# Keys and values from a folded weight, a narrower router matmul, and the second routing in other slots of the attention

## The chip, the cores and the metric

The kernel runs on one core of a Trainium2 chip. TensorE is called PE here, VectorE DVE, ScalarE ACT, GpSimd POOL and SyncE SP. The metric is the device time of one execution in microseconds (us), the median of three runs.

## The reference, cut to what matters

The input x has 16 sequences of 256 tokens with 128 numbers each, all in fp32. A mixture of experts (8 experts, 2 chosen for each token), then attention with 16 heads of 64, then the same mixture again:

```python
def ffn(x, centroids, Wp, bp, W1, b1, W2, b2):
    x_hyper = project_to_ball(x @ Wp + bp)      # scaled down where its norm is over 0.95
    c_proj  = project_to_ball(centroids)
    ...  # hyperbolic distance of x_hyper to the 8 centroids, from |x_hyper|^2, |c|^2 and the dot
    top_v, top_i = top_k(-dist, 2); top_w = softmax(top_v)
    h = gelu(x @ W1[e] + b1[e]); y = h @ W2[e] + b2[e]   # summed over the two experts by top_w

def attn(x, w_kv_down, w_kv_up, w_q, w_out):    # [128,128], [128,2048], [128,1024], [1024,128]
    latent_kv = x @ w_kv_down
    k, v = split(latent_kv @ w_kv_up)
    q = x @ w_q
    att = softmax(causal(q @ k.T * 64 ** -0.5))
    return (att @ v) @ w_out

x = x + 0.5 * ffn(layernorm(x))
x = x + attn(layernorm(x))
x = x + 0.5 * ffn(layernorm(x))
```

## The kernel before, in words

The program of each engine is written out by hand, with semaphores between engines. Tokens lie in 32 tiles of 128. Five stages follow each other:

1. First routing, four groups of 8 tiles. `group_moments`, `group_scale` and `group_experts` on DVE, `normalize`, `turned` and `squares` on ACT, `turn`, `route` and `positions` on PE. `route` does two matmuls a tile (L607 and L608): the normalized tokens times `router_w` (128 columns of the projection, 8 of dots with centroids), and a one-row matmul that adds the bias `router_b`. PE counts how many tokens went to each expert in `positions` (L615 to L617); it stands behind the `route` of the next group. DVE turns the counts into addresses in a list, and POOL writes the records of each tile with two indirect DMAs (`scatter`, L492). After the last group `owners` tells which expert owns each of the 23 blocks of 512 records. Meanwhile the expert weights are split into a high and a low part (`split_hi`, `split_lo`) and stored to DRAM, and those of the attention are split too (`split_att`).
2. First experts (`moe(0)`), 23 blocks, PE in three passes of high and low parts. SP loads the weights of four blocks ahead in `load_blocks`, once `owners` is done (L408), then waits until every list is written (L412), then loads the records. The results are written by POOL (L500) and added back.
3. Attention, one slot for each pair of heads, 128 pairs, 8 pairs to a sequence. PE in a slot i: scores of pair i+2 (L766), probabilities times values of i (L781), output of i-1 (L792), queries and keys of i+4 (L695 to L697), transposes of the probabilities of i+1 (L815). DVE takes the maximum (L1571), moves the context (L1579), inverts the sums (L1605) and moves half the transposed probabilities (L1615); ACT does the exponentials (L1020), the other half (L1032) and the queries and keys (L1041); POOL multiplies the probabilities by the inverted sums (L542). In some slots of each block of eight PE also turns the next sequence (`turn_tokens`, L704), multiplies it by the down projection (`latents`, three passes), computes values from the latents (`values`), and routes an earlier sequence for stage 5 (`turn_two`, `route_two`: L630, L637, L638). The constants at L305 to L310 set these slots.
4. Second routing. DVE's work on a group is cut into nine pieces (`group_piece`) and four places (`place_piece`), one a slot, in the slots after the group's last sequence is routed. The groups have 8, 8, 8, 4 and 4 tiles. POOL has the square roots (L520, L526, L531) and the scatters in its queue. The last group and much of the one before it come after the last pair.
5. Second experts (`moe(1)`), and the output.

Within one engine the instructions run in order, so what stands ahead in its queue delays what follows.

## Time and profile before

| What | us |
|---|---|
| median of the runs (lowest to highest) | 1146.92 (1146.75 to 1147.99) |
| the profiled execution's own time | 1146.57 |
| its span | 1144.8 |
| PE busy in the span | 934.9 (82%) |
| DVE busy | 805.6 (70%) |
| ACT busy | 681.6 (60%) |
| POOL busy | 571.3 (50%) |
| first routing, until PE's first expert work | 0 to 163 |
| first experts | 163 to 338 |
| attention | 338 to 898, its last slots to 908 |
| end of the second routing | 908 to 964 |
| second experts and output | 964 to 1145 |

The spans of the stages are read from PE's timeline. In a row of a timeline the first number is the start in us from the span's start, the second the duration; a row can stand for several equal instructions (x8), and the bracket at its end is the time that the engine stood idle before it and what ended that. Matmuls are pipelined, so the distance between starts tells their price, not the duration.

### The profile page before, as it was taken

The page shows a single profiled execution, that of the slowest core. Times are in us where ns is not written, and L with a number is a line of the kernel's source. Part 1 is how long each engine was busy: PE and PEld are TensorE (multiplying, and loading weights), DVE is VectorE, ACT ScalarE, POOL GpSimd, SP SyncE. Part 2 cuts the span into 40 slices and gives each one's busy share as a digit, 9 for nine tenths or more (in the row PEclk, how much of TensorE's full clock was granted, in tenths as well). Part 3 has the DMA queues.
Part 4 walks back from the last instruction along what each step waited for, and adds up shares of the span by engine and source line. Part 5 has one row for each costly group of instructions (what it writes and reads, how often), then busy time and mean ns, then how long its engine had stood idle before and what let it go on. Part 6 is the DMA issues. An engine that isn't in the chain of part 4 may idle for free.

```text
span 1144.8 us, 21284 instructions
## 1 busy us (share of the span) xinstructions
PE 934.9 (82%) x6223; PEld 744.8 (65%) x6223; DVE 805.6 (70%) x3185; ACT 681.6 (60%) x1940; POOL 571.3 (50%) x633
## 2 busy tenths in 40 slices
PE   4655029999979999999999998999989712999992
PEld 3433017777767787877778777777777502777771
DVE  6677827888858666677767677666787652888883
ACT  6122117777667676777776766676767402777771
POOL 1154744666563434344466543665446642466554
PEclk9999999999999999999999999999999955999996
DMA  9711665777645000000000000000000005577874
GB/s 330 306 36 36 226 225 172 238 248 261 204 124 202 2 1 2 2 2 1 4 19 16 6 2 2 15 21 6 2 1 16 22 24 211 186 243 243 260 225 146
DMA packets 58594, 122.68 MB, mean 107 GB/s; under 512 B 8297, under 2 KB 33265, under 8 KB 51569
## 3 DMA queue, kind: packets, MB, share of 16 engines
q1 hardware_dynamic: 47760, 100.38, 26.1%
q0 software_dynamic: 9984, 20.73, 5.3%
q8 instruction: 51, 0.84, 0.3%
q14 instruction: 63, 0.51, 0.1%
q10 hardware_dynamic: 736, 0.22, 0.1%
HBM read 77.67 MB, written 43.63 MB: 106 GB/s over the span
## 4 chain that ended last, share of the span: by engine, by line
PE 60%; DVE 17%; issue 9%; ACT 8%; POOL 4%; DMA 1%; DVEq 0%; POOLq 0%; ACTq 0%; SPq 0%
PE pair L781 6%; PE pair L766 6%; PE pair L815 5%; PE pair L792 5%; ACT big L1020 4%; PE pair L664 3%; PE pair L666 3%; PE pair L665 3%; PE pair L675 3%; PE pair L676 3%; PE pair L683 3%; PE pair L695 3%; PE pair L697 3%; PE pair L696 3%; PE pair L607 2%
## 5 line engine op out<-in xcount | busy, mean ns | idle before, releaser
L542 POOL TENSOR_TENSOR big<-big,row_rec 128x256 f32<-128x256 f32 (+1 forms) x256 | 206.3, 827 | 269.6 <-DVE row_rec L1605 269.6
L1020 ACT ACTIVATE big<-xg_mem,neg_max 128x128 f32<-128x128 f32 (+1 forms) x512 | 226.9, 444 | 153.2 <-DVE neg_max L1571 153.2
L500 POOL DMA_INDIRECT pair_out<-yout_mem,row_i x184 | 189.3, 1029 | 166.2 <-DVE yout_mem L1466 122.9
L492 POOL DMA_INDIRECT lists<-rec,pos_i x128 | 130.1, 1016 | 111.3 <-DVE pos_i L1241 77.4
L928 ACT ACTIVATE big<-pair,bias_at 128x512 f32<-128x512 f32 x184 | 126.8, 689 | 74.6 <-PE pair L666 70.5
L1447 DVE TENSOR_TENSOR ring_lo<-big,ring_hi 128x512 fp32r<-128x512 f32 x184 | 127.5, 693 | 54.9 <-ACT ring_hi L933 44.7
L1571 DVE CUSTOM_DVE_ANT_0 xg_mem<-pair,later 128x128 f32<-128x128 f32 (+1 forms) x512 | 151.9, 352 | 16.2 <-PE pair L766 15.8
L766 PE MATMUL pair<-xg_mem 64*128 64x256 f32 (+1 forms) x1024 | 118.2, 349 | 0.6 <-DVE neg_max L1571 0.6
L766 PEld LDWEIGHTS pair<-xg_mem 64*128 64x128 f32 x1024 | 88.2, 186 | 38.4 <-issue 28.6
L815 PE MATMUL pair<-ident,big 128*128 128x128 f32 x768 | 104.6, 272 | 2.3 <-POOL big L542 2.3
L1020 ACT ACTIVATION_READ_ACCUMULATOR big<-xg_mem,neg_max 128x1 f32 x512 | 95.7, 187 | 0.0
L792 PE MATMUL pair<-w_out_sb,big 128*128 128x128 f32 x512 | 91.0, 300 | 0.0
L1605 DVE RECIPROCAL row_rec<-row_sum 128x4 f32<-128x4 f32 x128 | 22.8, 178 | 96.7 <-ACT big L1020 96.1
L815 PEld LDWEIGHTS pair<-ident,big 128*128 128x128 f32 x768 | 86.9, 140 | 2.5 <-POOL big L542 2.5
L695 PE MATMUL pair<-seq_hl,att_w 128*128 128x256 f32 x256 | 82.6, 323 | 1.9 <-ACT xg_mem L1041 1.9
L652 PE MATMUL pair<-ident,xg_mem 128*128 128x128 f32 x184 | 29.5, 285 | 63.8 <-DMA xg_mem<-lists 63.8
L792 PEld LDWEIGHTS pair<-w_out_sb,big 128*128 128x128 f32 x512 | 66.7, 190 | 21.8 <-issue 21.8
L675 PE MATMUL pair<-ring_hi,wring_mem 128*128 128x512 f32 x184 | 80.0, 435 | 1.0 <-DVE ring_hi L1443 1.0
L664 PE MATMUL pair<-xb,wring_mem 128*128 128x512 f32 x184 | 74.7, 406 | 4.2 <-DVE xb L1435 4.2
L1041 ACT ACTIVATE xg_mem<-pair 128x512 f32<-128x512 f32 x128 | 74.1, 579 | 2.7 <-PE pair L697 2.7
L666 PE MATMUL pair<-xb,wring_mem 128*128 128x512 f32 x184 | 73.2, 398 | 0.0
L665 PE MATMUL pair<-xb,wring_mem 128*128 128x512 f32 x184 | 72.8, 396 | 0.0
(270 smaller groups left out, 2183.9 us busy)
## 6 DMA issues: line engine op xcount, KB each, us to landing
wring_mem<-wrec SPq DMA_DIRECT2D x46, 1024.0 KB, 6.5
lists<-empty SPq DMA_DIRECT2D x46, 264.0 KB, 5.0
xg_mem<-lists SPq DMA_DIRECT2D x46, 264.0 KB, 2.9
stage_mem<-pair_out SPq DMA_DIRECT2D x14, 512.0 KB, 7.8
wrec<-wring_mem SPq DMA_DIRECT2D x4, 1024.0 KB, 9.9
wrec<-att_w SPq DMA_DIRECT2D x4, 1024.0 KB, 12.2
pair_out<-yout_mem,row_i POOLq DMA_INDIRECT x184
x_tok<-in_x SPq DMA_DIRECT2D x4, 512.0 KB, 10.9
```

Source lines behind the costliest of these rows:

```text
L492: G.indirect_dma_start(lists[f][:, :], bass.IndirectOffsetOnAxis(ap=pos_i[n % 2][:, k, i:i + 1], axis=0), rec[:, t0 + i, :], None).then_in ...
L500: G.indirect_dma_start(pair_out[:, :], to, yout[n % 2][:, q, :], None).then_inc(y_stored[n % 2], 16)
L542: last = G.tensor_tensor(p_sb[k][:, :, cols], p_sb[k][:, :, cols], r, ALU.mult)
L675: T.matmul(y_bank[n % 2], ws[:, at:at + P], h_hi[s % HR], start=c == 0, stop=False)
L695: T.matmul(dst, lhs_hl[0], rhs_hl[1], start=True, stop=False)
L766: last = T.matmul(s_bank[j][:, dst], m[:, q0:q0 + P], m[:, SEQ:SEQ + keys], start=True, stop=True)
L792: last = T.matmul(o_bank[:, t * P:(t + 1) * P], ctx_sb[k][:, t * P:(t + 1) * P], w_out_sb[:, h, :], start=h == 0 and t == 0, stop=h == PAI ...
L815: last = T.transpose(t_bank[j][:, t * P:(t + 1) * P], p_sb[k][:, j, t * P:(t + 1) * P], ident[:])
L928: A(h_f[s % HR], h_bank[s % 3], ACT.Gelu, bias=bias_at[:, n % BLOCKS, c:c + 1]).then_inc(gelu_done, 1)
L1020: last = A(p_sb[k][:, j, cols], s_sb[k][:, j, cols], ACT.Exp, bias=neg_max[:, k, j, t:t + 1], scale=-1.0, accum_out=row_sum[:, k, j, t:t + 1])
L1447: V.tensor_tensor(h_lo[k], h_f[k], h_hi[k].bitcast(F32), ALU.subtract).then_inc(h_lo_done, 1)
L1571: last = V.tensor_tensor_reduce(s_sb[k][:, j, cols], s_bank[j][:, cols], later[:, cols], 1.0, 3e38, ALU.add, ALU.min, accum_out=neg_max[:, ...
```

## The change

Keys and values: the down projection is multiplied into the key and the value weights once (`fold`, four matmuls after the first routing, into PSUM), and the results are split. Keys and values are then computed straight from the normalized sequence, and `latents`, `lat_hi` and `lat_lo` are gone.

Router: `router_w` gets a 137th column, the product of the projection and the bias. One matmul a tile remains. DVE adds `bias_dots` when it reads the dots, and one more DVE instruction in `clip_squares` completes the squared norm.

First weights: `first_owners`, five small DVE instructions after the first group, names the experts of the first four blocks. SP loads their weights before it waits for the lists, in the first routing and, for stage 5, in the attention.

Slots: the second routing has groups of 8, 8, 6, 6, 2 and 2 tiles, tables of slots for their pieces, places and scatters, and counts into the context bank at the start of a slot. DVE takes maximum and context before the work for the preparation and the routing. The layer norm before the attention is taken by POOL (`layer_norm`), with its statistics four slots earlier.

```diff
-        X_AT, LAT_AT, V0_AT, V1_AT = 1, 2, (4, 5), (PAIRS - 1, PAIRS)
-        NORM2_AT, TURN2_AT, ROUTE2_AT, GROUP2_AT = 1, 2, 3, 4
-        PIECES, COUNT2_AT, PLACES = 9, 10, 4
+        LN_AT, X_AT, V0_AT, V1_AT = -4, 1, (5, 6), (PAIRS - 1, PAIRS)
+        MOMENTS2_AT, NORM2_AT, TURN2_AT, ROUTE2_AT, GROUP2_AT = 1, 2, 3, 4, 5
+        PIECES, PLACES = 9, 5
+        PIECE_AT = 3 * [[0, 4, 5, 6, 7, 8, 11, 12, 15]] + [[0, 1, 1, 2, 3, 4, 4, 5, 5], [0, 1, 1, 1, 2, 2, 2, 2, 2]]
+        PLACE_AT = 3 * [[14, 15, 16, 20, 21]] + [[6, 6, 7, 7, 8], [3, 3, 4, 5, 6]]
+        ROWS_AT = [[22 + 2 * t for t in range(m)] for t0, m in TOKEN_GROUPS[1][0:3]] + [[9, 9, 9, 12, 12, 12], [8, 8]]
...
             def load_blocks(f):
-                sp.wait_ge(owner_done, f + 1)
+                sp.wait_ge(first_done, f + 1)
                 for j in range(WR):
                     load_weights(f, j)
...
-            def ln_power(b):
+            def layer_norm(b):
                 pool.wait_ge(ln_in, b + 1)
                 G.tensor_tensor(rstd[:, 0:QT], var_eps[:, 0:QT], powers[:, 0:1].broadcast_to([P, QT]), ALU.pow) \
                     .then_inc(ln_root, 1)
+                pool.wait_ge(ln_root, b + 1)
+                if b > 0:
+                    pool.wait_ge(x_mm, b)
+                for t in range(QT):
+                    last = G.tensor_scalar(xn[:, t, :], x_tok[:, b * QT + t, :], mean_var[:, t, 0:1],
+                                           rstd[:, t:t + 1], ALU.subtract, ALU.mult)
+                last.then_inc(norm_done, 1)
...
-                    T.matmul(to, xT_r[g % 2][:, i * P:(i + 1) * P], router_w[:], start=True, stop=False)
-                    last = T.matmul(to, ones[0:1, :], router_b[0:1, :], start=False, stop=True)
+                    last = T.matmul(to, xT_r[g % 2][:, i * P:(i + 1) * P], router_w[:], start=True, stop=True)
...
+            def fold(k):
+                if k == 0:
+                    pe.wait_ge(late_loaded, LATE)
+                if k % 2 == 0:
+                    pe.wait_ge(att_loaded[k // 2], 16 * 2)
+                w = (work[:, WIDE:], big[:, 0:WIDE])[k // 2]
+                T.matmul(fold_ps[k // 2][:, k % 2 * HALF:(k % 2 + 1) * HALF], wd_sb, w[:, k % 2 * HALF:(k % 2 + 1) * HALF],
+                         start=True, stop=True).then_inc(fold_mm, 1)
...
-            def latents(b):
-                pe.wait_ge(x_lo_done, b + 1)
-                three_passes(aux_bank[:, 0:SEQ], [m[:] for m in wd_hl], x_hl[b % 2]).then_inc(lat_mm, 1)
...
-                    three_passes(qk_bank[:, SEQ:], [m[:, h * P:(h + 1) * P] for m in wuk_hl], lat_hl[b % 2]) \
+                    three_passes(qk_bank[:, SEQ:], [m[:, h * P:(h + 1) * P] for m in wuk_hl], x_hl[b % 2]) \
...
+            for k in range(4):
+                fold(k)
+            pe.wait_ge(att_lo, len(att_hl))
             moe(0)
...
-            def clip_squares(n2):
+            def clip_squares(n2, dots):
                 m = n2.shape[1]
+                link(V.scalar_tensor_tensor(n2, dots[:, :, E], 2.0, n2, ALU.mult, ALU.add))
                 return V.tensor_scalar(n2_clip[:, 0:m], n2, BALL_EPS * BALL_EPS, None, ALU.max)
...
+            def first_owners(f):
+                link(V.tensor_tensor(first_owner[:], block_no[:, 0:WR].unsqueeze(2).broadcast_to([P, WR, E]),
+                                     last_block[:, 0, :].unsqueeze(1).broadcast_to([P, WR, E]), ALU.is_ge))
+                link(V.tensor_reduce(first_sum[:], first_owner[:], AX.X, ALU.add))
+                link(V.tensor_copy(first_i[:], first_sum[:]))
+                link(V.tensor_scalar(first_i[:], first_i[:], E - 1, None, ALU.bitwise_and))
+                V.tensor_scalar(first_w[f][:], first_i[:], float(P), None, ALU.mult).then_inc(first_done, 1)
```

PE before, the end of the slot in which a sequence is routed (transposes of probabilities, then the router, then the next slot's scores):

```order
L815 MATMUL pair<-ident,big 128x128 x6
L637 MATMUL pair<-router_w,xT_r 128x136
L638 MATMUL pair<-router_b,ones 128x136
L637 MATMUL pair<-router_w,xT_r 128x136
L638 MATMUL pair<-router_b,ones 128x136
L766 MATMUL pair<-xg_mem 128x256 x2
```

PE with the change, the same place (L843 is the transposes, L673 the router, L791 the scores, L809 probabilities times values):

```order
L843 MATMUL pair<-ident,big 128x128 x6
L673 MATMUL pair<-router_w,xT_r 128x137 x2
L791 MATMUL pair<-xg_mem 128x256 x2
L791 MATMUL pair<-xg_mem 128x128 x2
L809 MATMUL pair<-yout_mem,work 64x256 x2
```

Two bias matmuls are gone from this slot, which is one slot later in the block than before.

DVE before, the turn of a slot in which the next sequence is split (L1535); L1571 is the maximum of the scores:

```order
L1605 RECIPROCAL row_rec<-row_sum 128x4
L1615 COPY y_mem<-pair 128x384
L1535 TENSOR_TENSOR seq_hl<-pair,seq_hl 128x256
L1571 ISA xg_mem,neg_max<-pair,later 128x128
L1571 ISA neg_max 128x1
```

DVE with the change, the same slot (L1582 moves the context, L1554 splits the sequence, L1630 inverts the sums, L1640 moves probabilities):

```order
L1571 ISA xg_mem,neg_max<-pair,later 128x256
L1571 ISA neg_max 128x1
L1582 COPY big<-pair 128x256
L1554 TENSOR_TENSOR seq_hl<-pair,seq_hl 128x256
L1321 SCALAR_TENSOR_TENSOR norm<-mean_var,norm 128x2
L1630 RECIPROCAL row_rec<-row_sum 128x4
L1640 COPY yout_mem<-pair 128x384
```

The split moved from ahead of the maximum to behind the context.

POOL with the change, the slot at the start of a block (L573 multiplies the probabilities, L541 is the layer norm's square root, L548 its subtraction and scaling, L554 the root for the second routing):

```order
L573 TENSOR_TENSOR big<-big,row_rec 128x2x256
L541 TENSOR_TENSOR rstd<-var_eps,powers 128x2
L548 TENSOR_SCALAR xT_r<-x_tok,mean_var,rstd 128x128 x2
L573 TENSOR_TENSOR big<-big,row_rec 128x2x128
L573 TENSOR_TENSOR big<-big,row_rec 128x2x256
L554 TENSOR_TENSOR norm<-norm,powers 128x2
```

Before, POOL had only the square root there, ahead of the probabilities' multiplication, and DVE had the two of L1528.

## Rows read from the trace of the kernel before

**Rows 1.** Windows of the span: busy us (x instructions) by engine, PEclk, DMA, GB/s
```profile
0.00:163.00 163.00, 63.66 (x193) 45.61 (x193) 107.56 (x527) 39.10 (x113) 69.27 (x87) 1.00 0.55 198
...
338.00:898.00 560.00, 538.41 (x4420) 438.56 (x4419) 401.52 (x1905) 392.30 (x1414) 278.17 (x328) 1.00 0.06 20
898.00:964.00 66.00, 13.77 (x88) 10.53 (x87) 29.73 (x149) 5.96 (x23) 31.14 (x31) 0.61 0.28 104
```

**Rows 2.** Timeline of PE, routing of the first group: start us, us, engine, line
```profile
20.05 0.82 PE L608 MATMUL pair<-router_b,ones 1*128 1x136 f32 x2
...
30.55 0.82 PE L608 MATMUL pair<-router_b,ones 1*128 1x136 f32 x2
```

**Rows 3.** Timeline of DVE, first routing; in brackets the idle time before
```profile
32.08 0.17 DVE L1116 TENSOR_SCALAR tok_s<-n_r 128x8 f32<-128x8 f32 x1 [7.20 <-ACT pair L887]
...
48.66 0.17 DVE L1197 COPY ex<-pair 128x8 f32<-128x8 f32 x1 [2.34 <-PE pair L617]
...
76.84 0.17 DVE L1199 TENSOR_TENSOR ex<-pair,cnt 128x8 f32<-128x8 f32 x1 [5.27 <-PE pair L617]
...
107.61 0.17 DVE L1199 TENSOR_TENSOR ex<-pair,cnt 128x8 f32<-128x8 f32 x1 [5.32 <-PE pair L617]
```

**Rows 4.** Timeline of POOL, first and last of the last group's sixteen scatters
```profile
136.97 0.96 POOL L492 DMA_INDIRECT lists<-rec,pos_i  x1 [2.69 <-DVE pos_i L1241]
...
158.08 0.96 POOL L492 DMA_INDIRECT lists<-rec,pos_i  x1 [0.30 <-issue]
```

**Rows 5.** Timeline of PE, start of the first expert stage
```profile
163.15 1.11 PE L652 MATMUL pair<-ident,xg_mem 128*128 128x128 f32 x4 [34.66 <-DMA xg_mem<-lists]
```

**Rows 6.** Waits of PE from 163 to 338: us in total, times, longest
```profile
PE pair L695 <- DVE work L1547: 1.7, 1, 1.7
```

**Rows 7.** Timeline of PE, one block of eight pairs in the attention
```profile
486.23 0.92 PE L766 MATMUL pair<-xg_mem 64*128 64x256 f32 x8
...
490.21 0.37 PE L695 MATMUL pair<-seq_hl,wd_hl 128*128 128x256 f32 x1
...
490.74 0.92 PE L766 MATMUL pair<-xg_mem 64*128 64x256 f32 x8
492.21 0.87 PE L781 MATMUL pair<-yout_mem,work 128*64 128x256 f32 x8 [0.54 <-ACT yout_mem L1032]
...
495.25 0.49 PE L638 MATMUL pair<-router_b,ones 1*128 1x136 f32 x2
495.67 0.50 PE L637 MATMUL pair<-router_w,xT_r 128*128 128x136 f32 x2
...
521.49 0.92 PE L766 MATMUL pair<-xg_mem 64*128 64x256 f32 x8
```

**Rows 8.** Timeline of PE, one block's start and the next's, beside routing
```profile
685.18 0.92 PE L766 MATMUL pair<-xg_mem 64*128 64x256 f32 x8
...
724.02 0.92 PE L766 MATMUL pair<-xg_mem 64*128 64x256 f32 x8
```

**Rows 9.** Timelines of PE, DVE and POOL, end of attention
```profile
898.32 0.92 PE L766 MATMUL pair<-xg_mem 64*128 64x256 f32 x8
...
908.72 0.42 DVE L1585 TENSOR_TENSOR x_tok<-x_tok,pair 128x256 f32<-128x256 f32 x1
...
926.90 0.17 DVE L1119 TENSOR_SCALAR tok_s<-root_on 128x4 f32<-128x4 f32 x1 [7.45 <-POOL root_on L526]
...
951.63 0.96 POOL L492 DMA_INDIRECT lists<-rec,pos_i  x1 [0.30 <-issue]
...
963.69 1.11 PE L652 MATMUL pair<-ident,xg_mem 128*128 128x128 f32 x4 [29.13 <-DMA xg_mem<-lists]
```

**Rows 10.** Groups of POOL by shape, whole span: busy us, mean ns, idle before
```profile
L542 POOL TENSOR_TENSOR big<-big,row_rec 128x256 f32<-128x256 f32 x128 | 78.5, 613 | 269.6 <-DVE row_rec L1605 269.6
...
L531 POOL TENSOR_TENSOR root_v<-tok,powers 128x16 f32<-128x16 f32 x3 | 8.7, 2896 | 0.0
```

**Rows 11.** Groups of DVE by shape, from 338 to 898
```profile
L1301 DVE TENSOR_SCALAR norm<-mean_var 128x2 f32<-128x2 f32 x15 | 9.5, 631 | 0.5
```

More of the change, by code:

```diff
@@ L16, with macaron_block @@
 BLOCK = 512
-def macaron_block(nc, x, w_down, wq, wuk, wuv, w_out, centroids, wp_t, wp, bp, w, bias, out):
+def macaron_block(nc, x, w_down_t, wq, wuk, wuv, w_out, centroids, wp_t, wp, bp, w, bias, out):
     BATCH, SEQ, D = x.shape
@@ L178, in macaron_block @@
         w_row = sb("w_row", [P, BLOCKS], I32)
+        first_owner = sb("first_owner", [P, WR, E])
+        first_sum = sb("first_sum", [P, WR])
+        first_i = sb("first_i", [P, WR], I32)
+        first_w = [sb(f"first_w{f}", [P, WR], I32) for f in range(2)]
         first = [sb(f"first{k}", [P, BQ]) for k in range(2)]
@@ L337, in macaron_block, with due, counted @@
         LAST_GROUP = len(TOKEN_GROUPS[1]) - 1
-        assert group_slot(LAST_GROUP) == LAST_SLOT and group_slot(LAST_GROUP - 1) + COUNT2_AT + PLACES < LAST_SLOT
-        def group_step(i, at):
+        assert group_slot(LAST_GROUP) == LAST_SLOT
+        def due(i, table):
+            return [(g, p) for g in range(LAST_GROUP) for p, at in enumerate(table[g]) if i == group_slot(g) + at]
+        def counted(i):
             for g in range(LAST_GROUP):
-                if i == group_slot(g) + at:
+                if i == group_slot(g) + PLACE_AT[g][0]:
                     return g
-            return None
+            return LAST_GROUP if i == LAST_SLOT else None
         @block.sync
@@ L420, in load_blocks @@
                             fetch(f, g)
-                for g in range(2, len(TOKEN_GROUPS[f])):
+                for g in range(2, len(BACK_GROUPS[f])):
                     fetch(f, g)
@@ L489, in scatter @@
                     pool.wait_ge(lists_empty, 16 * BLOCKS * (f + 1))
-                for i in tiles or range(m):
+                for i in range(m) if tiles is None else tiles:
                     for k in range(TOP):
@@ L767, in attention_slot @@
                     last.then_inc(s_mm, 1)
+                g = counted(i)
+                if g is not None:
+                    positions_two(g, i)
                 if live(i):
@@ L829, in attention_slot @@
                     turn_two(b)
-                b = prepared(i, LAT_AT)
-                if b is not None:
-                    latents(b)
                 b = routed(i, ROUTE2_AT)
@@ L1576, in attention_slot @@
                     dve.wait_ge(pv_mm, n + 1)
+                    if counted(i) is not None:
+                        place_piece(counted(i), 0)
                     if n >= 2:
@@ L1579, in attention_slot @@
                     V.tensor_copy(ctx_sb[k], ctx_bank[:, 0:SEQ]).then_inc(ctx_done, 1)
+                b = prepared(i - 1, X_AT)
+                if b is not None:
+                    x_lo(b)
+                for t in range(QT):
+                    b = prepared(i - 1, V0_AT[t])
+                    if b is not None:
+                        values_0(b, t)
+                b = routed(i - 1, ROUTE2_AT)
+                if b is not None:
+                    dots_two(b)
                 b = routed(i, 0)
@@ L1650, in _ @@
             moe(1)
-            for g in range(2, len(TOKEN_GROUPS[1])):
+            for g in range(2, len(BACK_GROUPS[1])):
                 add_back(1, g)
```

280 lines of the change are left out of this document (116 added, 164 removed).

## The prediction

> **What bounds the kernel now.** I read the windows of the span first [rows 1]. From 338 to 898 PE is busy 538.4 of 560 us and idle 21.6, so the attention is PE's: an instruction taken from PE there shortens the kernel, one on another engine only where PE waits for it. Up to 163 PE is busy 63.7 us and DVE 107.6: the first routing is DVE's, with pauses. In the 66 us from 898 to 964 nobody is busy for half the time, so a chain of single instructions sets the length.
>
> Then the timelines. In the first routing DVE waits four times [rows 3]: 7.20 us for the first group's squared norms, then 2.34, 5.27 and 5.32 us for counts (the reader is to see PE named as what ended them). PE is late because it has a bias matmul for each tile: eight starts from 20.05 to 30.55 are 1.50 us apart, so each of the two matmuls of a tile takes 0.75 [rows 2]. The stage ends with POOL: sixteen scatters from 136.97 to 158.08, 1.41 us each, and PE starts 5.1 us after the last was issued [rows 4, 5]. In the end part, from the last pair's output at 908.72, DVE waits 7.45 us for a root that stands in POOL's queue behind scatters, and PE starts the second experts 12.1 us after the last scatter [rows 9].
>
> **The change, part by part**, against the profiled execution's own 1146.57 us.
>
> *First routing.* PE's route of a group loses 8 x 0.75 = 6.0 us. The first group's norms come 6.0 earlier, of the 7.20 waited. The counts stand behind the next group's route, which ends 6.0 earlier as well, so 2.34 + 5.27 + 5.32 = 12.9 us go. DVE gets two more instructions a group; at 0.17 us and about 0.2 with its link [rows 3] that is 4 x 0.45 = 1.8, and the five of the first owners 1.0. Sum: -6.0 - 12.9 + 2.8 = -16.1. What is late next is POOL: its sixteen scatters of 1.41 us make 22.5 a group (20.3 without the slower ones), and DVE's group now takes some 25, so POOL still waits for the last group's addresses (2.69 before) and all 16 arrive. The four fold matmuls and the splits hang on the weights' stores, which follow DVE's last splits and move along; DVE's list of work after the last address (owners and three splits, some 10 us) hides beside 21 us of scatters. If that cover were gone it would cost the few us by which it sticks out. I take -16; bounds -12 and -18.
>
> *First experts.* The latents of the first sequence go (0.5), and values stand a block earlier, so that they no longer wait for DVE behind the adding back, 1.7 [rows 6], of which DVE's backlog gives some back. I take -2; bounds 0 and -3.
>
> *Attention, PE's work.* The latents take from 490.21 to 490.74, 0.53 us; a bias matmul 0.42 (495.25 to 495.67), two a sequence [rows 7]. 15 x 0.53 = 8.0, and 14 x 0.84 = 11.8 before the last blocks. Together -19.8, which is sure as long as PE is the bound. The 137th column is under 1% of 0.42.
>
> *Attention, PE's waits.* A block of eight takes 35.26 us (486.23 to 521.49), and its waits are the 0.54 at 492.21 and 0.2 in the slot before [rows 7]. They come where DVE has a split or the dots ahead of the maximum, and waits for ACT there. With the maximum and the context first this goes: 13 x 0.74 = 9.6. I leave 1.3 for what remains. Blocks with pieces of routing are longer: two take 38.84 [rows 8], one 36.9, the others 35.3 to 35.9, together 12.1 us over the plain one, 1.7 of it the counts on PE, which stay. The new tables keep heavy slots (new addresses and values in one slot, weights and moments in another, addresses' rows of 13 links and a split in a third): 13 links are 2.6 us, on top of DVE's average of 3.1 a slot (401.5 / 128, [rows 1]), in slots that average 4.4 (35.26 / 8). So I take back only 3. In the last eight slots two groups' pieces stand together and DVE is the bound for a while: +1.7. Attention: -19.8 - 9.6 + 1.3 - 3.0 + 1.7 = -29.4, with 0.6 for the first block -30. Bounds: -18 (no wait goes) and -40 (19.8 and nearly all the 21.6 of idle).
>
> *End part*, counted from the start of the scores of the last pair, 898.32. Before: 10.4 to the last output, 18.2 to the first piece after the root, 24.7 to the last scatter's issue, 12.1 to PE: 65.4 [rows 9]. After: DVE has 12 instructions of the last but two group's rows, 14 and 17 of pieces of the small group in the last three slots, 43 x 0.2 = 8.6, where 9 stood (1.8): the last output is at 17.2. Then 18.2 less the 7.45 waited, less two bias matmuls at 0.75 (1.5), plus eight instructions of new blocks ahead of the moments (1.6) and addresses ahead of the scale, with about 1 us of waiting for six scatters in POOL's queue: 12.7. The pieces and places are the same chain, and four scatters less at 1.41: 24.7 - 5.6 = 19.1. PE starts 5.1 after the last issue, as in the first stage [rows 4, 5], since the weights were fetched during the attention and the records need not queue behind them. Sum 54.1, -11.3. Bounds -3 and -16. A larger owners table (1104 columns for 920) ends some 3 us before PE needs it.
>
> *Layer norm on POOL.* No row shows a subtraction with two scalars there. The nearest are two-input multiplications of 256 columns in 0.613 us, 2.4 ns a column, and a power of 16 columns in 2.896, 180 ns a column [rows 10]. By the one the two of 128 columns take 0.6 us, by the other 46. I take the first, as it is arithmetic like it: it then hides in POOL's 282 us of idle time [rows 1].
>
> Sum: -16 - 2 - 30 - 11.3 = -59.3, so 1087.3 for this execution, and the median lies 0.35 above it: 1087.5.
>
> **A rule against it.** DVE's two-column instruction at L1301 takes 0.631 us on average in the attention [rows 11], where instructions of that size take 0.17 in the first routing [rows 3]; in the attention it stands right behind the inverted sums that start POOL's multiplication. The Trainium skill, "SBUF — State Buffer", section "Who interferes with whom", says that certain VectorE instructions and GpSimd ones take a shared port in turn, and that the second to issue is blocked until the first ends. This trace agrees. By that rule the layer norm on POOL lengthens what DVE stands behind, and the moments, moved ahead of the sums, are freed.
>
> **Rivals.** *The waits stay* (0.20). A block has 33.4 us of PE's work where it had 34.5, so PE may catch up with ACT and DVE and wait for them instead: L542 beside DVE's pieces holds small instructions by 0.46 us each. For it: DVE's moved pieces and L1301's 0.63. Against: six of the eight slots of a plain block already run without a wait. Then -16 - 2 - 20 - 8 = -46: 1101. *More goes* (0.12): all the excess of the blocks with routing and the end's doubled work vanish, 8 + 4 more: 1075. *The fetched weights don't pay* (0.07): the second experts' start keeps 12.1 us after the last scatter, as the records' landing itself is slow: 1094.5. *POOL's layer norm is dear, and the kernel slower* (0.04). Its place is between the sums of a block's first slot and `turn_tokens` at the end of its second. POOL is idle 282 / 128 = 2.2 us a slot on average, so after the multiplication and the root some 2.5 us are free there. Each us over this is paid by 15 blocks; from 3.9 over, that is from 3.2 us for one instruction (25 ns a column, between the two rows), the 59 are eaten. At the power's rate it is 15 x 43 = 650 us more, about 1740. Against it: the first sequence aside, nothing of its kind is slow on POOL but powers. That the change doesn't do what it says, the fold or the first owners coming too late for the first experts, has 0.01.
>
> **How the numbers follow.** The forecast of 1087.5 has 0.56, its own range 1080 to 1095. To hold 8 in 10 the range takes in most of the case where waits stay and part of that where more goes: 1076 to 1104. Within 0.2% (2.3 us, about what this kernel's runs can tell) only odd sums of cases fall: 0.01. Slower 0.04, faster 0.95.
>
> **What would show it.** Right: PE's first expert transposes at 147 us, DVE's count waits gone; plain blocks at 33.3 to 33.6 us; the wait for L781 under 10 us in the attention; four weight fetches of 1 MB in its middle, PE 5 us after the last scatter. Wrong: blocks above 34.5 us with PE waiting for ACT or DVE; waits of PE for the layer norm's output; a last output more than 20 us after the last scores.

## The result and the profile of the changed kernel

The changed kernel takes 1091.32 us (median of four runs, 1090.38 to 1091.99); the kernel before took 1147.45 on the same chip in the same session. The ratio is 0.9508, 95% interval 0.9496 to 0.9520. So it is 56.1 us faster. The forecast was 1087.5, which is 3.8 us less than measured. The profiled execution took 1091.99 us with a span of 1089.9, against 1146.57 and 1144.8 before.

The page of the changed kernel: busy time by engine, then the granted clock of PE in 40 slices of 27 us.

```profile
PE 892.0 (82%) x6059; PEld 714.4 (66%) x6059; DVE 797.5 (73%) x3228; ACT 678.1 (62%) x1923; POOL 597.1 (55%) x669
...
PEclk9655569999989999999999999999999856999996
```

PE lost 43 us of work. The clock row has slices at half level in the first routing, a dip in the twelfth slice, at the start of the attention, and half level in the end part; the prediction counted with none of them. The first of these is not new, though [rows 1] give 1.00 up to 163 us before. The same eight transposes of 128x128, first in the kernel before, where the profile says 1.00 from 50 to 100 us, then in the changed kernel, where it says 0.57:

```profile
60.27 1.97 PE L595 MATMUL pair<-ident,rec 128*128 128x128 f32 x8 [11.65 <-ACT rec L870]
```

```profile
54.14 1.97 PE L623 MATMUL pair<-ident,rec 128*128 128x128 f32 x8 [15.85 <-ACT rec L894]
```

They take the same 1.97 us. Six such transposes take 0.82 us at full level and 1.54 at half (below), so both kernels ran the first routing at half level, and the 1.00 of the kernel before is not to be trusted there.

The timeline rows behind [rows 4] and [rows 5], of the changed kernel: POOL's last scatter and PE's first expert transposes. The columns are start, length, engine, line, operation; in brackets the idle time before and what ended it.

```profile
142.56 0.96 POOL L518 DMA_INDIRECT lists<-rec,pos_i  x1 [0.31 <-issue]
...
147.78 0.88 PE L688 MATMUL pair<-ident,xg_mem 128*128 128x128 f32 x3 [26.10 <-DMA xg_mem<-lists]
```

The first experts start at 147.78 where they started at 163.15. The waits of DVE in this stage (engine, line, what for: total, times, longest) are now only two: 5.1 us for the input, as before, and the one below. The counts of [rows 3] are not among them, and the 7.20 us for the first group's norms are 2.1:

```profile
DVE dot_on L1278 <- ACT pair L911: 2.1, 1, 2.1
```

One block of eight slots that shares its time with nothing, from the first scores of one sequence to those of the next, is 414.22 - 381.27 = 32.95 us, where [rows 7] had 35.26:

```profile
381.27 0.92 PE L791 MATMUL pair<-xg_mem 64*128 64x256 f32 x8
...
414.22 0.92 PE L791 MATMUL pair<-xg_mem 64*128 64x256 f32 x8
```

The first block is another matter. These are PE's rows between its first scores and its first transposes of probabilities, and then windows of the same time (length, busy us of PE with instructions, PEld, DVE, ACT, POOL, then granted clock, DMA share, GB/s):

```profile
314.15 0.92 PE L791 MATMUL pair<-xg_mem 64*128 64x256 f32 x8 [0.51 <-DVE neg_max L1571]
316.25 0.38 PE L731 MATMUL pair<-seq_hl,att_w 128*128 128x256 f32 x1 [1.17 <-ACT xg_mem L1056]
...
319.56 1.54 PE L843 MATMUL pair<-ident,big 128*128 128x128 f32 x6 [2.35 <-POOL big L573]
...
314.00:318.40 4.40, 1.89 (x14) 1.53 (x14) 1.28 (x11) 4.06 (x17) 3.46 (x5) 1.00 0.14 45
318.40:325.20 6.80, 5.64 (x25) 3.95 (x25) 1.91 (x10) 2.03 (x6) 2.67 (x4) 0.50 0.74 214
325.20:345.00 19.80, 18.68 (x159) 15.09 (x157) 16.29 (x65) 14.26 (x51) 9.93 (x13) 1.00 0.83 300
```

PE pauses twice, and in the second pause the granted clock falls to 0.50, the lower of its two levels, for 6.8 us. Six transposes take 1.54 us there and 0.82 later. The first block takes 36.45 us, where it took 34.28 before, in a stretch in which the clock stayed at full level. But the kernel before has the same two pauses:

```profile
334.11 0.39 PE L695 MATMUL pair<-seq_hl,att_w 128*128 128x256 f32 x1 [1.03 <-ACT xg_mem L1041]
...
337.41 0.87 PE L815 MATMUL pair<-ident,big 128*128 128x128 f32 x6 [2.32 <-POOL big L542]
```

In the 7.7 us from its first scores (329.70) PE was busy 3.73 us with 29 instructions, and in the changed kernel (from 311.83) also 3.73 with 29. The pauses alone do not tell the two kernels apart.

The end part, rows that answer to [rows 9]: scores of the last pair, last output, first piece behind the last root, last scatter, second experts.

```profile
853.21 0.92 PE L791 MATMUL pair<-xg_mem 64*128 64x256 f32 x8
...
873.71 0.42 DVE L1599 TENSOR_TENSOR x_tok<-x_tok,pair 128x256 f32<-128x256 f32 x1 [2.29 <-PE pair L820]
...
885.68 0.17 DVE L1134 TENSOR_SCALAR tok_s<-root_on 128x2 f32<-128x2 f32 x1 [2.08 <-POOL root_on L560]
...
903.89 0.97 POOL L518 DMA_INDIRECT lists<-rec,pos_i  x1 [0.30 <-issue]
...
909.10 0.69 PE L688 MATMUL pair<-ident,xg_mem 128*128 128x128 f32 x2 [16.27 <-DMA xg_mem<-lists]
```

Stage by stage, all from the two traces (us):

| stage | before | after | change | forecast |
|---|---|---|---|---|
| to the first experts | 163.15 | 147.78 | -15.4 | -16 |
| first experts, to the first scores | 166.55 | 164.05 | -2.5 | -2 |
| attention, to the scores of the last pair | 568.62 | 541.38 | -27.2 | -30 |
| end part, to the second experts | 65.37 | 55.89 | -9.5 | -11.3 |
| second experts and output | 181.11 | 180.83 | -0.3 | 0 |

The attention divides further. Fourteen blocks at the plain block's saving of 2.33 us make -32.6. The first block gives 2.2 back. The ten blocks with routing exceed plain ones by 13.3 in all instead of 12.0, that is +1.3. The last eight slots take 2.0 more. The forecast had -28.1 for the first of these (-19.8 - 9.6 + 1.3), then -0.6, -3.0 and +1.7. So 4.5 us more gained in plain blocks hid part of 7.4 us lost against the forecast in the other three.

### The profile page after: what moved, and what is told of

The parts are those of the page before. It is cut to its first block, busy times and chain, and to the rows that moved or that the text cites. A ratio compares the mean times of both kernels' runs of the same rounds, so it can differ in the third digit from the quotient of the medians.

```text
span 1089.9 us, 20994 instructions
## 1 busy us (share of the span) xinstructions
PE 892.0 (82%) x6059; PEld 714.4 (66%) x6059; DVE 797.5 (73%) x3228; ACT 678.1 (62%) x1923; POOL 597.1 (55%) x669
## 4 chain that ended last, share of the span: by engine, by line
PE 69%; DVE 14%; POOL 7%; issue 6%; ACT 2%; DMA 1%; POOLq 0%; DVEq 0%; SPq 0%; ACTq 0%
PE pair L791 9%; PE pair L809 9%; PE pair L843 7%; PE pair L820 7%; PE pair L731 4%; PE pair L732 4%; PE pair L733 4%; PE pair L700 3%; PE pair L702 3%; PE pair L701 3%; PE pair L711 3%; PE pair L712 3%; PE pair L719 3%; POOL pair_out L526 2%; POOL lists L518 2%
## 5 line engine op out<-in xcount | busy, mean ns | idle before, releaser
L573 POOL TENSOR_TENSOR big<-big,row_rec 128x256 f32<-128x256 f32 (+1 forms) x256 | 206.4, 828 | 224.0 <-DVE row_rec L1630 223.6
L1571 DVE CUSTOM_DVE_ANT_0 xg_mem<-pair,later 128x128 f32<-128x128 f32 (+1 forms) x512 | 152.4, 354 | 82.5 <-PE pair L791 82.5
L791 PE MATMUL pair<-xg_mem 64*128 64x256 f32 (+1 forms) x1024 | 119.0, 351 | 0.5 <-DVE neg_max L1571 0.5
L791 PEld LDWEIGHTS pair<-xg_mem 64*128 64x128 f32 x1024 | 88.7, 187 | 39.8 <-issue 31.9
L843 PE MATMUL pair<-ident,big 128*128 128x128 f32 x768 | 106.6, 276 | 2.4 <-POOL big L573 2.3
L843 PEld LDWEIGHTS pair<-ident,big 128*128 128x128 f32 x768 | 87.9, 142 | 3.2 <-POOL big L573 3.2
L711 PE MATMUL pair<-ring_hi,wring_mem 128*128 128x512 f32 x184 | 79.8, 434 | 1.0 <-DVE ring_hi L1476 1.0
L712 PE MATMUL pair<-ring_hi,wring_mem 128*128 128x512 f32 x184 | 72.2, 392 | 0.0
L719 PE MATMUL pair<-ring_lo,wring_mem 128*128 128x512 f32 x184 | 72.1, 394 | 0.0
## 6 DMA issues: line engine op xcount, KB each, us to landing
wrec<-att_w SPq DMA_DIRECT2D x4, 1024.0 KB, 11.1
```

Of the source, the lines that this page charges most:

```text
L573: last = G.tensor_tensor(p_sb[k][:, :, cols], p_sb[k][:, :, cols], r, ALU.mult)
L711: T.matmul(y_bank[n % 2], ws[:, at:at + P], h_hi[s % HR], start=c == 0, stop=False)
L791: last = T.matmul(s_bank[j][:, dst], m[:, q0:q0 + P], m[:, SEQ:SEQ + keys], start=True, stop=True)
L843: last = T.transpose(t_bank[j][:, t * P:(t + 1) * P], p_sb[k][:, j, t * P:(t + 1) * P], ident[:])
L1571: last = V.tensor_tensor_reduce(s_sb[k][:, j, cols], s_bank[j][:, cols], later[:, cols], 1.0, 3e38, ALU.add, ALU.min, accum_out=neg_max[:, ...
```

## The experiments

All kernels below were timed against the kernel before on the same chip; each statement on a stage is read from its trace.

### The bias matmuls

```diff
-last = T.matmul(to, xT_r[...], router_w[:], start=True, stop=True)
+T.matmul(to, xT_r[...], router_w[:], start=True, stop=False)
+last = T.matmul(to, ones[0:1, :], zero_row[0:1, :], start=False, stop=True)
```

The same in `route_two`.

> The changed kernel with a second one-row matmul (a row of zeros) behind each tile's routing matmul, in both routings. If each of the prediction's terms is right, the first experts start 15 to 19 us later (6.0 us more on PE in the first route, and three waits of DVE for counts come back), a block of the attention is 0.84 us longer (11.8 in all), and the end part 1.5 longer: about 1121 us. Rival, waits of PE in the attention take up the two matmuls: blocks longer by 0.4 or less, 1115 us or below. Rival for the first routing: DVE and POOL bound it and PE's second matmul shows only in the first group: experts 6 us later, 1111 us.

1122.09 us, +30.8. Waits of DVE in its first routing, and PE's start of the experts:

```profile
DVE ex L1219 <- PE pair L646: 9.7, 2, 5.0
DVE dot_on L1283 <- ACT pair L914: 7.3, 1, 7.3
...
DVE ex L1217 <- PE pair L646: 1.3, 1, 1.3
...
164.14 0.66 PE L691 MATMUL pair<-ident,xg_mem 128*128 128x128 f32 x2 [25.85 <-DMA xg_mem<-lists]
```

The counts' waits are back, 11.0 us, and the first one is 7.3 again. The first experts start 16.4 us later, inside the 15 to 19 expected; DVE and POOL do not cover the bias matmuls. In the attention a plain block takes 34.09 us (397.57 to 431.65), 1.14 more. That is 0.57 for each bias matmul, where the prediction took 0.42 from [rows 7], the distance of two starts. Most of the difference stands in the rows. PE in a slot with the router, first in the kernel before, then in the changed one:

```profile
494.92 0.40 PE L637 MATMUL pair<-router_w,xT_r 128*128 128x136 f32 x2
...
496.52 0.49 PE L766 MATMUL pair<-xg_mem 64*128 64x256 f32 x2
```

```profile
475.21 0.63 PE L673 MATMUL pair<-router_w,xT_r 128*128 128x137 f32 x4
475.78 0.49 PE L791 MATMUL pair<-xg_mem 64*128 64x256 f32 x2
```

From the first router matmul to the next scores it is 1.60 us for two tiles with the bias and 0.57 without: 1.03 for two bias matmuls. A router matmul takes 0.28 without one beside it; with it the two take 0.33 (to 495.25) and 0.43 (495.67 to 496.10). The bias matmul makes its neighbours dearer, and 0.42 leaves that out. The end part did not get longer (55.0 us from the last scores to the second experts, 55.9 in the changed kernel), so the 1.5 us expected there are not borne out.

### The order on DVE, both ways

```diff
 def attention_slot(i):          # DVE, changed kernel
+    (x_lo, values_0, dots_two)
     if live(i + 2): (maximum)
     if live(i): (context)
-    (x_lo, values_0, dots_two)
```

> The changed kernel with DVE's splits, values and dots put back ahead of the maximum in each slot of the attention; nothing else. If the order removed the waits of 0.74 us a block, the blocks are that much longer: +9.6, about 1101 us. Rival, the waits went with the latents and the bias matmuls (less work before the maximum), and the order does nothing: +0 to +3, 1091 to 1094 us.

1091.48 us: no difference (ratio 0.9507 against 0.9508). A plain block is 33.02 us. The same edit the other way round, on the kernel before:

> The kernel before with only the maximum and the context put ahead of DVE's splits, values and dots in a slot. If the order removes the waits by itself: -9.6 us, about 1138 us. If it is the latents that make the waits (a latent matmul waits for DVE's split either way): within 2 us of the kernel before, 1145 to 1149 us.

1138.89 us, ratio 0.9921 (0.9908 to 0.9935): some 9 us faster, and 7.9 between the two traces. Waits of PE from 360 to 890 us, first of the kernel before, then with the order alone:

```profile
PE pair L781 <- issue: 7.5, 11, 1.8
PE pair L781 <- ACT y_mem L1032: 7.3, 9, 1.5
PE pair L781 <- ACT yout_mem L1032: 6.2, 11, 0.7
```

```profile
PE pair L781 <- ACT y_mem L1032: 6.7, 9, 1.5
PE pair L781 <- issue: 5.4, 10, 1.8
```

The eleven waits for ACT's copy into `yout_mem`, the 0.54 of [rows 7], are gone by the order, and a plain block goes from 35.28 to 34.65. So the order does remove the waits in the kernel before, as forecast. But in the changed kernel they are gone without it too. DVE has no split of latents there and no subtraction of the layer norm; which of these makes it early enough was not tried apart. The gain of a plain block is 0.63 for the waits, 1.14 for two bias matmuls, and the rest, 0.56, for the latents: 2.33 in all. The latents' part was not tried by itself; it agrees with the 0.53 of [rows 7].

### Weights fetched early

```diff
 def load_blocks(f):
-    sp.wait_ge(first_done, f + 1)
+    sp.wait_ge(owner_done, f + 1)
```

with all rows of weights taken from `w_row`.

> The changed kernel without the early fetch: the weights of the first blocks are asked for after the owners of all blocks are known, as before. If the 12.1 us between the last scatter's issue and the second experts came from the weights behind the owners: PE starts about 12 us after the last issue where it now takes 5.2, and the time is +7, about 1098 us; the first experts start as now, since there the owners are ready long before the last scatter. Rival, the records' landing sets it either way: within 1 us of the changed kernel, 1091 us.

1104.31 us, +13.0: nearly twice what was expected. Rows of this kernel (last scatter, end of the owners' table on DVE, second experts) and the DMA issues there (what, how many, KB each, us from issue to landing); then the end of the owners' table in the kernel before:

```profile
904.19 0.97 POOL L515 DMA_INDIRECT lists<-rec,pos_i  x1 [0.31 <-issue]
...
905.51 1.11 DVE L1400 TENSOR_REDUCE bias_at<-xT_r 128x115 f32<-128x920 f32 x1
...
920.49 0.90 PE L685 MATMUL pair<-ident,xg_mem 128*128 128x128 f32 x3 [27.35 <-DMA xg_mem<-lists]
...
wring_mem<-wrec SPq DMA_DIRECT2D x4, 1024.0 KB, 7.0
xg_mem<-lists SPq DMA_DIRECT2D x5, 264.0 KB, 9.6
```

```profile
946.74 1.11 DVE L1377 TENSOR_REDUCE bias_at<-xT_r 128x115 f32<-128x920 f32 x1
```

PE starts 16.3 us after the last scatter. In the kernel before the table ended at 947.85, ahead of the last scatter at 951.63 [rows 9], and the four weight transfers ran beside the last scatters. Here, with four scatters fewer in the last group, the table ends at 906.62, 2.4 us behind the last scatter, and 4 MB of weights stand before and beside the first records: 9.6 us to land here, 4.5 in the changed kernel. SP also issues the first record only at 911.31, 7.1 us behind the last scatter, as it issues the weights from 907.35 on; in the changed kernel it is 2.5 us. So the early fetch is worth 11.1 us in this trace. The forecast read 7 (12.1 less 5.1) from a kernel in which part of the fetch was hidden; its end value, 5.1 us behind the last issue, was right (5.2).

### The layer norm on POOL

```diff
 def layer_norm(b):              # POOL
+    for t in range(QT):
+        G.tensor_scalar(twice[:, t, :], x_tok[...], mean_var[...], rstd[...], ALU.subtract, ALU.mult)
     for t in range(QT):
         last = G.tensor_scalar(xn[:, t, :], ...)
```

> The changed kernel with POOL's layer norm done twice in each block of the attention, the first time into a tile that nobody reads. It tests the price of the rival in which POOL's layer norm is dear: 2.5 us free behind the multiplication and the root. The pair of subtractions takes about 1.6 to 2.1 us by the trace of the changed kernel, so twice is 3.2 to 4.2: by the rival's account 0.7 to 1.7 us a block on the path, 15 blocks, +10 to +25 us. Rival, the norm is asked for early enough that POOL's delay is not seen by PE: within 1 us, 1091 us, and only POOL's busy time grows by 26 to 32 us.

1114.58 us, +23.3. First the instruction in the changed kernel, from 345 to 850 us, then the waits of PE in the kernel with the norm done twice:

```profile
L548 POOL TENSOR_SCALAR xT_r<-x_tok,mean_var,rstd x28: 787/799/804, 363.3 to 803.6; 128x128 f32<-128x128 f32 x28
```

```profile
PE pair L744 <- POOL xT_r L552: 19.2, 14, 1.6
```

One subtraction takes 0.80 us, 6.2 ns a column, so the pair takes 1.6 and not 0.6. Doing it twice adds 1.6 us on POOL, and a plain block is 1.56 longer (389.28 to 423.79 is 34.51). So nothing is left free behind the pair: it just fits. The rival's 2.5 us of room was too much by 0.9, and the price of the pair too little by 1.0; both errors together still fitted into the room.

Where the subtraction stood before:

```diff
 def layer_norm(b):              # POOL keeps the root
-    for t in range(QT): (subtraction)
 def attention_slot(i):          # DVE
     (copy of the transposed probabilities)
+    if b is not None: ln_apply(b)
```

> The changed kernel with the layer norm's subtraction put back on DVE, at the end of the slot where it stood before; POOL keeps the root. Two instructions of 128 columns, some 0.5 us a block on DVE. If POOL's pair of 1.6 us is all hidden and DVE has room too, the time is the same within 1 us, 1091 us. If DVE is the engine that is late in these slots, +0.3 to 0.5 a block: 1096 to 1099 us.

1108.74 us, +17.4, far outside both expectations. Waits of DVE from 350 to 860 us in this kernel:

```profile
DVE xT_r L1551 <- POOL rstd L541: 26.1, 14, 1.9
```

DVE does not lack the 0.5 us of work; it waits 1.9 us a block for POOL's root, which ends just when DVE's subtraction starts, and everything behind DVE's wait is late: 0.96 us for PE in a plain block. In the kernel before, the root (408.64 to 409.33) stood ahead of the multiplication of the slot (411.35), and DVE's subtraction came at 412.90, 3.6 us behind it. So this is not the old arrangement but a part of the new one: with the root in its new place, the subtraction on POOL is what keeps DVE from standing still.

### The clock at the start of the attention

```diff
+def fill(count, to=7):
+    for _ in range(count):
+        T.matmul(bank[to][:, 0:P], ident[:], ident[:], start=True, stop=True, ...)
 # PE, attention
+if i == -1: fill(3)             # ahead of the wait for the queries' copy
+if n == 0: fill(7)              # ahead of the wait for the first probabilities
```

> The changed kernel with ten matmuls of 128 columns, whose results nobody reads, in PE's two pauses ahead of the first scores' normalization (1.17 and 2.35 us long). In the changed kernel the granted clock is at half from 318.41 to 325.23, right after these pauses, and the first block takes 36.45 us where a plain one takes 32.95. If the pauses bring the half clock: it stays at full level there, the first block is 2 to 3 us shorter, about 1089 us. If the half level comes from something else: it is there as before, the matmuls cost nothing or a few tenths, 1091 to 1092 us.

```profile
318.40:325.20 6.80, 6.06 (x50) 4.94 (x49) 2.27 (x11) 4.00 (x15) 3.38 (x5) 1.00 0.51 138
```

The clock stays at 1.00 from 318.4 to 325.2, and the first block takes 34.53 us instead of 36.45. PE's two pauses shrink to 0.31 and 0.74 us. So filling them keeps the clock up, and that is worth 1.9 us. It does not show that the pauses bring the dip by themselves, as the kernel before had them and no dip; the kernel with the bias matmuls back has the dip too (0.50 from 333.5 to 340.3). What sets the two apart stays open. The whole kernel is at 1090.79 (1090.00 to 1091.42), which four to five runs do not tell from 1091.32; the span of the profiled execution is 1.3 us shorter. The seven matmuls in the second pause took 1.72 us in all (14 instructions).

The same before the two runs of the experts:

```diff
+fill(16, 3); pe.wait_ge(listed[0][GROUPS - 1], ...); fill(3, 3)
 moe(0)
 ...
+fill(14); pe.wait_ge(listed[1][LAST_GROUP], ...); fill(2)
 moe(1)
```

> The changed kernel with matmuls that nobody reads ahead of both runs of the experts: 16 and 3 in the 26 us of PE's idle time before the first, 14 and 2 in the 12 us before the second. In the changed kernel both begin with 6.8 and 6.6 us at half clock. If activity ahead of them brings the full level: these stretches are at full clock, and each run of the experts ends up to 3 us earlier: about 1086 us. If it does not, or the records' landing and DVE's splits bound those first blocks anyway: within 1 us of the changed kernel, 1091 us.

1090.22 us (1090.08 to 1092.08): no difference that can be told. With it PE was busy 8.4 of the 18 us ahead of the first experts and 2.6 of the 14 ahead of the second, and the clock had not risen when they began (0.56 from 909 to 915). The stages take 164.0 and 181.8 us, where they took 164.1 and 180.8. What the full clock would give there stays open. One thing came that was not looked for. This kernel fills none of the pauses at the start of the attention, and its half level stands earlier, ahead of them:

```profile
310.10:313.50 3.40, 3.40 (x16) 2.78 (x17) 0.75 (x7) 1.84 (x2) 2.48 (x4) 0.51 0.12 39
```

The pauses are then 0.80 and 1.34 us, the clock is 1.00 again from 313.6, and the first block takes 33.93 us. So the place of the dip moves from kernel to kernel, and with it what it costs.

### The end part

```diff
-[(0, 8), (8, 8), (16, 6), (22, 6), (28, 2), (30, 2)]
+[(0, 8), (8, 8), (16, 6), (22, 6), (28, 4)]
```

> The changed kernel with one last group of four tiles where it has two of two tiles each. The prediction put 1.7 us of DVE's pieces in the last slots and a last output 17.2 us behind the last scores; it came at 20.5. If the small group's pieces (two groups at once) make the output late, it comes at 13 to 15 us, that is 5 to 7 earlier, and the last slots before it run as plain ones; against it four scatters more behind the last addresses (5.1 us) and weights of the whole last group: total 1088 to 1093 us. Rival, the output is late by PE's half clock and by DVE's other work: it stays at about 20, and the total is +5, 1096 us.

1093.71 us, +2.4. The last output comes 14.4 us behind the last scores instead of 20.5, and the last scatter 24.5 us behind the first piece instead of 18.2. So the small group costs 6.1 ahead of the output and saves 6.3 on scatters and links, and 1.7 more at the root. The prediction had 6.2 for it (31 of its 43 instructions at 0.2). What is left, 14.4 where the kernel before had 10.4, is not the small group's. The prediction had 0.6 for the rest (12 instructions of the group of six, 2.4 us, for 1.8 before); it is 4.0. It belongs to the group of six, whose places are in the last pairs' slots, and perhaps to the half clock from 857.7 on. These two were not told apart.

### Where the excess of the blocks with routing is

```diff
-PLACE_AT = 3 * [[14, 15, 16, 20, 21]] ...   ROWS_AT = [[22 + 2 * t ...
+PLACE_AT = 3 * [[14, 15, 19, 20, 22]] ...   ROWS_AT = [[23 + 2 * t ...
```

> The changed kernel with two entries of the tables moved for the three first groups: the addresses from the slot of offset 16 to 19, and their rows with the carry from 21 to 22, the scatters one slot later. In the changed kernel the slots at these offsets are 0.6 and 1.0 us longer than the same slots of a plain block, and the one behind the latter 0.7 to 1.3: 2.5 to 2.9 a group, 7.8 of the 13.3 us by which the blocks with routing exceed plain ones. If it is DVE's pieces falling together with its splits and dots: 1 to 2 us a group less, 1086 to 1089 us. Rival, the scatters on POOL make these slots long: the excess moves one slot on with them and the total stays, 1091 us.

1095.27 us, 4 slower: the theory failed. Behind the first group the slots at offsets 16 and 21 were as long as before (0.56 and 0.97 over a plain one) though their pieces had moved. Behind the other two the slot at 16 was too (0.63 and 0.61), while the excess at 21 went and 1.46 and 1.39 came at offset 20, where there was none. New excess of 0.96 also came in slots that now had scatters. The ten blocks with routing exceed plain ones by 16.3 us, where it was 13.3. The scatters now fall into slots in which POOL also has the layer norm or a root, and PE waits for POOL's multiplication (waits of PE from 345 to 860 us):

```profile
PE pair L843 <- POOL big L573: 3.8, 5, 1.4
```

The same with the fill of the start added:

> The kernel of the moved entries with the ten matmuls ahead of the first scores' normalization, which took the half clock and 1.9 us from the first block. If the two gains add: the time of the moved entries less 1 to 2, 1084 to 1088 us. Rival, one hides the other or neither gains: 1090 us.

1094.73 us, and the first block takes 34.55: the 1.9 us again, and no more than that.

The rows of the changed kernel show what was misread. DVE ahead of PE's wait at 566.84, with PE's row:

```profile
564.36 0.26 DVE L1317 TENSOR_SCALAR norm<-mean_var 128x2 f32<-128x2 f32 x1
564.43 0.19 DVE L1196 TENSOR_TENSOR tok<-tok,root_v 128x16 f32<-128x16 f32 x1
...
566.13 0.17 DVE L1630 RECIPROCAL row_rec<-row_sum 128x4 f32<-128x4 f32 x1
566.22 0.53 DVE L1640 COPY y_mem<-pair 128x384 f32<-128x384 f32 x1
...
566.84 0.87 PE L809 MATMUL pair<-y_mem,work 128*64 128x256 f32 x8 [0.90 <-issue]
```

The bracket of PE's row names no releaser, but DVE's copy of the probabilities (L1640, from 566.22) ends at 566.75, 0.09 us ahead. Ahead of it DVE has the moments of the next routing (L1309 to L1317, 0.9 us) and the nine links of the weights (L1196 to L1205, 1.8 us). The pieces that make the slot of offset 21 long stand in the slot of offset 20: PE's wait shows one slot later. The second theory, to set apart what stands together at offsets 15, 20 and 21, keeping the scatters in slots of their old kind:

```diff
-PLACE_AT = 3 * [[14, 15, 16, 20, 21]]
+PLACE_AT = 2 * [[14, 14, 16, 19, 22]] + [[14, 14, 16, 19, 21]]
-ROWS_AT = [[22 + 2 * t ...
+ROWS_AT = [[(24, 24, 22)[g] + 2 * t ...
```

> The changed kernel with the ten matmuls ahead of the first scores' normalization, and other slots for the pieces of the three first groups: the new blocks beside the counts (offset 14) instead of beside the layer norm's statistics (15), the weights at 19 instead of beside the moments (20), and for the first two groups the rows at 22 instead of beside the split (21), with their scatters at 24, 26 and on, that is in slots of the same kind as now. The theory after the first try: PE's wait comes one slot after the one in which DVE has more than about 5 us of work, and it ends with DVE's copy of the transposed weights, which stands behind the pieces: 0.5 us behind offset 15, 0.9 behind 20, 0.6 behind 21. By it these go, 1.5 to 2.5 a group, 5 to 7 in all, and with the first block's 1 to 2 the time is 1083 to 1086 us. Rival, the excess goes with the number of pieces and not with their place: 1089 to 1091 us; and if the later scatters cost what they cost in the first try, 1094 us.

1089.13 us (1087.50 to 1089.63, ratio 0.9491, 0.9478 to 0.9504). That is 2.2 under the changed kernel; all five runs lie below its four, though the intervals of the ratios overlap. It has the fill of the start too. The excess of the ten blocks went from 13.3 to 10.2, about half of the 5 to 7 expected, and the whole time by 2.2 where 5 to 8 were expected. The waits of PE from 345 to 850 and the row of a new one:

```profile
PE pair L815 <- issue: 4.8, 11, 1.1
PE pair L746 <- POOL xT_r L548: 1.6, 3, 0.6
```

```profile
562.83 0.44 PE L746 MATMUL pair<-ident,xT_r 128*128 128x128 f32 x2 [0.56 <-POOL xT_r L548]
```

PE's waits of this kind went from 10.6 (18 waits, L809) to 4.8 us, as the theory has it. But at offset 20 PE now waits for POOL's layer norm: the weights' links at 19 make the inverted sums late, POOL's multiplication starts later, and behind it the norm, which had no room left. The 0.97 us behind the weights went, and 0.77 at offset 20 came.

## Why the prediction was right, and where not

The time fell into the range, and the first routing, the first experts and the early weights came by the mechanisms that were forecast. The attention is near its forecast partly by luck, as errors of 4.5 and 7.4 us stand against each other.

- **First routing: right.** Forecast -16, measured -15.4. The mechanism is shown by the experiment with a second matmul: 11.0 us of waits for counts and 5.2 of the first norms came back. PE's term was too small: the routing of the first group took 12.0 us before (19.32 to 31.30) and takes 4.0 now, 8.0 less and not 6.0, since the 1.50 us of a tile were halved between a dear and a cheap matmul. It did not matter, as DVE got back 5.1 of its 7.20. The start 5.1 us behind the last issue is 5.2.
- **First experts: right**, -2.5 against -2. PE's 1.7 us for DVE [rows 6] are not among its waits any more.
- **Attention, PE's work: mechanism right, term too small.** Two bias matmuls are 1.14 us a block and not 0.84. The step that failed is reading the price from the distance of two starts alone, which leaves out what the bias matmul adds to the router matmuls beside it: 1.03 of the 1.14 us stand in the slot itself.
- **Attention, waits: right in size for the kernel before** (0.63 a block, forecast 0.74), with a reason that is only one of two: the order removes the waits, and so does DVE's smaller work. The forecast of 33.3 to 33.6 for a plain block does not follow from its own terms, which give 33.15 (35.26 - 0.53 - 0.84 - 0.74); it is 32.95. The sign that the wait for L781 (now L809) would be under 10 us in the attention was not met: 10.9 us from 330 to 850, nearly all of it in blocks with routing, and 15.0 with the last slots.
- **First block: wrong.** -0.6 was forecast, +2.2 came. The term that the prediction put at nothing is the clock: 6.8 us at half level inside the block. Filling PE's pauses gave 1.9 us back. Why the clock fell there and not in the kernel before, with the same pauses, stays open.
- **Blocks with routing: wrong.** "So I take back only 3": nothing was taken back, 1.3 were added. The heavy slots that it named are there; the step that failed is that the new tables would still be lighter than the old. PE's waits show where DVE has two kinds of work in one slot, 0.97 us behind the weights and moments, and setting these apart gave 3.1 us.
- **End part: right to 1.8.** The step that failed is the last output at 17.2 behind the last scores: it came at 20.5. It counted the small group's pieces right (6.1 for 6.2) and the group of six too low, at 0.6 for 4.0. The experiment with one last group shows the two. One of the signs that it gave for being wrong, a last output more than 20 us behind, was met. The parts behind it were each within 0.9.
- **Early weights: end state right, value of the edit too small**, 11.1 us instead of 7, since fewer scatters uncover the fetch.
- **Layer norm on POOL: taken 0.6 us, is 1.6**, and the room was 1.6 and not 2.5. It cost nothing here, by an error in each direction. The rival of the dear norm would have decided from 2.8 us for one instruction ((1.6 + 3.9) / 2), where it said 3.2.

The rule against the change held, and so did what it says of the layer norm. The moments' instruction of two columns (L1317), now ahead of the inverted sums that start POOL's multiplication, has a mean of 252 ns in the changed attention, where L1301 had 631 [rows 11]. With the subtraction back on DVE, so that POOL is idle there, the same instruction (L1309) takes 169. The groups, changed kernel first:

```profile
L1317 DVE TENSOR_SCALAR norm<-mean_var 128x2 f32<-128x2 f32 x15 | 3.8, 252 | 0.5
...
L1309 DVE TENSOR_SCALAR norm<-mean_var 128x2 f32<-128x2 f32 x15 | 2.5, 169 | 0.5
```

The ends agree. In the kernel before it runs from 412.45 to 412.99, and POOL's multiplication beside it ends at 412.96; in the changed kernel it runs from 397.56 to 397.82, and POOL's subtraction ends at 397.80. So it is free of the multiplication, and held a little by the layer norm.

The Trainium skill, "SBUF — State Buffer", section "Who interferes with whom", says that certain VectorE and GpSimd instructions take a shared port in turn. By that rule the instruction waits for POOL's to end; the traces agree.

## What to carry to other kernels

When an engine bounds a stage, work taken from it pays in full and small waits of other causes can vanish twice over, so add up work first and give each wait to one cause only. Take the price of an instruction from a stretch with it and one without, neighbours included. A piece moved to an engine with idle time fits only into the room between what it waits for and who waits for it: measure that room by doing the piece twice. And look for a wait's cause one step earlier in the releasing engine's queue than the place where it shows, or the piece that is moved is the wrong one.

## What was not expected of the hardware

- The same pauses of TensorE can come with a half clock or without. At the start of the attention pauses of 1.17 and 2.35 us came with 6.8 us at 0.50, while the kernel before had 1.03 and 2.32 us there and stayed at 1.00. Matmuls in the pauses kept the level at 1.00 in all three kernels that had them, worth 1.9 us.
- A granted clock of 1.00 in a profile can be wrong: eight transposes took 1.97 us in the first routing under 1.00 before and under 0.50 now. Compare the duration of a known instruction.
- A DVE instruction of two columns takes 169 ns when POOL is idle, and 524 to 887 ns beside POOL's multiplication, always ending within 0.03 us of it.
- A one-row bias matmul of 137 columns lengthens the attention by 0.57 us; in the first routing, at half clock, a tile takes 1.50 us with it [rows 2] and 0.50 without (4.0 for eight). One row is not cheaper in proportion.
- A subtraction and multiplication with two scalars for each partition takes POOL 6.2 ns a column, where a product of two tensors takes 2.4 [rows 10].
